# Experts' down projection on split high/low operands, three weight sets in rotation, and the first overflow tile as a ninth step

**Trace summary.** One profiled execution on the slowest core, in us unless ns is written; L12 is line 12 of the kernel. 1 busy time (PEld: TensorE's weight loads), 2 busy tenths in 40 slices (PEclk: granted clock), 3 DMA queues, 4 the chain that ended last, 5 costly groups with the idle time before them and its releaser, 6 DMA issues.

```text
span 802.1 us, 20492 instructions
## 1 busy us (share of the span) xinstructions
PE 766.3 (96%) x8324; PEld 643.6 (80%) x8324; DVE 390.8 (49%) x781; ACT 408.2 (51%) x2111; POOL 176.3 (22%) x144
## 2 busy tenths in 40 slices
PE   4999999999999999999999999999987879999986
PEld 4888888878788888788888879788876777768664
DVE  6455455454566445646655464665552532323221
ACT  1467667874577778646777864676871100000000
POOL 4024224222223322212232321133210020000000
PEclk9999999999999999999999999999999989999999
DMA  8161223011122311111340121133206669999900
GB/s 302 54 264 55 56 82 100 28 55 54 54 67 67 107 54 54 54 52 28 110 107 28 31 60 45 55 80 86 75 3 235 239 149 388 355 354 351 345 2 12
DMA packets 42157, 94.22 MB, mean 117 GB/s; under 512 B 13006, under 2 KB 13006, under 8 KB 42064
## 3 DMA queue, kind: packets, MB, share of 16 engines
q1 hardware_dynamic: 40768, 89.77, 33.5%
q0 software_dynamic: 1296, 3.15, 1.6%
HBM read 71.90 MB, written 22.32 MB: 117 GB/s over the span
## 4 chain that ended last, share of the span: by engine, by line
PE 86%; issue 6%; ACT 3%; DMA 2%; DVE 1%; POOL 1%; POOLq 0%; SPq 0%; ACTq 0%; DVEq 0%
PE ps_proj L939 23%; PE ps_proj L953 22%; PE ps_s L970 9%; PE ps_pv L997 8%; PE ps_s L1189 7%; PE ps_pv L1200 7%; PE ps_m L1068 3%; ACT e_sb L472 3%; PE ps_m L915 2%; PE ps_m L1051 2%; PE ps_m L1018 1%; DMA slots<-x_row,slot_i 1%; DMA ctx_raw<-in_ctx_t 1%; PE ps_m L1057 1%; PE ps_m L1088 1%
## 5 line engine op out<-in xcount | busy, mean ns | idle before, releaser
L472 ACT ACTIVATE e_sb<-ps_s,nmax 128x128 f32<-128x128 f32 x1012 | 354.3, 402 | 174.3 <-DVE nmax L619 174.3
L472 ACT ACTIVATION_READ_ACCUMULATOR e_sb<-ps_s,nmax 128x1 f32 x1012 | 244.8, 242 | 0.0
L619 DVE TENSOR_REDUCE nmax<-ps_s 128x4 f32<-128x512 f32 x253 | 157.1, 684 | 71.0 <-PE ps_s L970 71.0
L382 POOL TENSOR_TENSOR v_scaled<-v_raw,rz 128x512 f32<-128x512 f32 x64 | 68.0, 1063 | 431.5 <-issue 251.7
L939 PE MATMUL ps_proj<-ctx_hi,wk_hi 128*128 128x256 f32 x512 | 148.7, 290 | 4.4 <-POOL ctx_lo L367 4.4
L939 PE MATMUL ps_proj<-ctx_lo,wk_hi 128*128 128x256 f32 x512 | 145.4, 284 | 0.0
L939 PE MATMUL ps_proj<-ctx_hi,wk_lo 128*128 128x256 f32 x512 | 145.4, 284 | 0.0
L939 PEld LDWEIGHTS ps_proj<-ctx_hi,wk_hi 128*128 128x128 f32 x512 | 98.8, 193 | 7.9 <-POOL ctx_lo L367 4.8
L953 PE MATMUL ps_proj<-wv_hi,ctx_hi 128*128 128x512 f32 x256 | 104.2, 407 | 0.0
L953 PE MATMUL ps_proj<-wv_lo,ctx_hi 128*128 128x512 f32 x256 | 99.9, 390 | 0.0
L953 PE MATMUL ps_proj<-wv_hi,ctx_lo 128*128 128x512 f32 x256 | 99.7, 390 | 0.0
(11 more groups left out here) (144 smaller groups left out, 733.7 us busy)
## 6 DMA issues: line engine op xcount, KB each, us to landing
w<-in_w SPq DMA_DIRECT2D x18, 2048.0 KB, 9.7
slots<-x_row SPq DMA_DIRECT2D x32, 513.0 KB, 6.6
ctx_raw<-in_ctx_t SPq DMA_DIRECT2D x32, 512.0 KB, 4.1
xs<-slots SPq DMA_DIRECT2D x9, 513.0 KB, 5.2
wqkv<-in_wqkv_t SPq DMA_DIRECT2D x1, 3072.0 KB, 14.6
b<-in_b SPq DMA_DIRECT2D x9, 256.0 KB, 11.5
wkv_raw<-in_wk SPq DMA_DIRECT2D x1, 1024.0 KB, 5.5
wq_sb<-in_wq SPq DMA_DIRECT2D x1, 1024.0 KB, 7.9
```

Source lines behind the costliest of these rows:

```text
L382: nc.gpsimd.tensor_tensor(out=v_scaled[:, t % 2, :].rearrange("p (h d) -> p h d", d=DH), in0=v_raw[:, t % 4, :].rearrange("p (h d) -> p h ...
L472: last = nc.scalar.activation(e_sb[:, t % 2, h * L:(h + 1) * L], banks[k][:, g, :], ACT.Exp, bias=nmax[:, t % 2, h:h + 1], scale=1.0, accu ...
L619: nc.vector.tensor_reduce(nmax[:, t % 2, :].rearrange("p (g k) -> p k g", k=G)[:, k, :], banks[k][:, :, :], AX, ALU.max, negate=True).then ...
```

**Old kernel.**

| what | before |
|---|---|
| time, median of 3 runs | 809.51 us (809.28 to 814.27) |
| the profiled execution's own time | 803.84 us |
| its span in the profile | 802.1 us |
| PE (TensorE matmul) busy | 766.3 us, 96% of the span |
| DVE (VectorE) busy | 390.8 us, 49% |
| ACT (ScalarE) busy | 408.2 us, 51% |
| POOL (GpSimd) busy | 176.3 us, 22% |
| granted TensorE clock, mean | 0.995 |

**Computes.**

```python
x = x + _L0_xattn_ref(_layernorm(x), ctx_1024, ctx_1024, ...)
x = x + _L0_attn_ref(_layernorm(x), w_qkv, b_qkv)
x = x + _L0_ffn_ref(_layernorm(x), Wr, br, W1, b1, W2, b2)

def _L0_ffn_ref(x, Wr, br, W1, b1, W2, b2):   # 512 tokens, D 512, H 1024, E 8 experts
    tokens = x.reshape(-1, d)
    probs = softmax(tokens @ Wr + br)
    expert = argmax(probs)
    max_prob = take_along_axis(probs, expert)
    h = relu(einsum('td,edh->teh', tokens, W1) + b1)
    y = einsum('teh,ehd->ted', h, W2) + b2
    return take_along_axis(y, expert) * max_prob
```

**Patch.** The down projection of a step is computed from a high and a low part of the hidden rows and of W2: high by high, high by low and low by high, 24 fp32r matmuls in place of 8 float32 ones. ScalarE copies the weights and the hidden rows to fp32r tiles, VectorE subtracts these from the originals to get the low parts, in halves. Each of three weight sets has semaphores of its own, and the sets rotate over the steps; the third is loaded ahead of the experts, around the local heads' transfers. The first overflow tile is step nine of the same straight sequence, and the loop is left for further ones.

```diff
+        w2_low = [place(f"w2_low{i}", [P, J, D], F32R, at[f"w2_{i}"]) for i in range(3)]
+        w2_hi = [place(f"w2_hi{i}", [P, J, D], F32R, at["wo_sb"] + i * 4 * J * D) for i in range(2)]
+        h_hi = place("h_hi", [P, J, P], F32R, at["v2d"])
...
+        h_low = place("h_low", [P, J, P], F32R, at["h_t"])
...
             for s in range(2):
                 load_up(s, s, up_in[s])
                 load_down(s, s, down_in[s])
+            load_up(2, 2, up_in[2])
             local_heads(NB - 1)
+            load_down(2, 2, down_in[2])
             sp.wait_ge(scattered, NB * 16)
             for k in range(3):
                 load_slots(k, k * CAP, xs_in[k])
...
-            with sp.If(n_over > 0):
-                e = sp.value_load(plan_i[0:1, 0:1], min_val=0, max_val=E - 1)
-                load_up(2, e, o_w_in)
-                load_down(2, e, o_w_in)
-                tile = sp.value_load(plan_i[0:1, OVER:OVER + 1], min_val=0, max_val=E * CAP - 1)
-                load_slots(3, tile, o_xs_in)
-            for k in range(2, E):
-                s = k % 2
-
-                sp.wait_ge(ht_ready, 2 * (k - 1))
-                if k > 2:
-                    sp.wait_ge(y_out[1 - s], 16 * ((k - 1) // 2))
+            tile = sp.value_load(plan_i[0:1, OVER:OVER + 1], min_val=0, max_val=E * CAP - 1)
+            load_slots(3, tile, o_xs_in)
+            over_e = sp.value_load(plan_i[0:1, 0:1], min_val=0, max_val=E - 1)
+            for k in range(3, E + 1):
+                e = k if k < E else over_e
+
+                sp.wait_ge(ht_ready, 2 * (k - 2))
+                load_up(k % 3, e, up_in[k % 3])
+
+                sp.wait_ge(y_ready, k - 2)
+                load_down(k % 3, e, down_in[k % 3])
+                if k < E:
+                    sp.wait_ge(y_out[(k - 3) % 2], 16 * ((k - 1) // 2))
                     load_slots(k % 3, k * CAP, xs_in[k % 3])
-                load_up(s, k, up_in[s])
-
-                sp.wait_ge(y_ready, k - 1)
-                load_down(s, k, down_in[s])
...
             for k in range(E):
                 pool.wait_ge(y_ready, k + 1)
                 store_y(k % 3, k % 2).then_inc(y_out[k % 2], 16)
+            pool.wait_ge(y_ready, E + 1)
+            store_y(3, 0).then_inc(y_out[0], 16)
...
+            def split_w2(k):
+
+                act.wait_ge(down_in[k % 3], k // 3 * 32 + 32)
+                wait(act, y_done, k - 1)
+                for i in range(2):
+                    some = slice(4 * i, 4 * i + 4)
+                    nc.scalar.activation(w2_hi[k % 2][:, some, :], w2_sb[k % 3][:, some, :], ACT.Copy
+                                         ).then_inc(w2_high, 1)
+
+            def split_hidden(k):
+
+                for i in range(2):
+                    some = slice(4 * i, 4 * i + 4)
+                    act.wait_ge(h_made, 2 * k + i + 1)
+                    nc.scalar.activation(h_hi[:, some, :], h_t[:, some, :], ACT.Copy).then_inc(h_high, 1)
+
+            act.wait_ge(x1n_ready, 2 * NB)
+            split_w2(0)
+            act.wait_ge(scattered, NB * 16)
+            for k in range(E + 1):
+                if k < E:
+                    split_w2(k + 1)
+                split_hidden(k)
...
+            def low_hidden(k, i):
+
+                some = slice(4 * i, 4 * i + 4)
+                dve.wait_ge(h_high, 2 * k + i + 1)
+                nc.vector.tensor_tensor(h_low[:, some, :], h_t[:, some, :], h_hi[:, some, :].bitcast(F32), ALU.subtract
+                                        ).then_inc(ht_ready, 1)
+
+            def low_w2(k):
+
                 for i in range(2):
...
+                    some = slice(4 * i, 4 * i + 4)
+                    dve.wait_ge(w2_high, 2 * k + i + 1)
+                    nc.vector.tensor_tensor(w2_low[k % 3][:, some, :], w2_sb[k % 3][:, some, :],
+                                            w2_hi[k % 2][:, some, :].bitcast(F32), ALU.subtract).then_inc(w2_split, 1)
...
-            for k in range(E + 1):
-                if k < E:
+            low_w2(0)
+            for k in range(E + 2):
+                if k <= E:
                     take_x(k)
                 if k:
-                    take_y((k - 1) % 2, (k - 1) % 3, k - 1, down_in[(k - 1) % 2], (k + 1) // 2 * 32, (k - 1) // 2 * 16)
-                if k < E:
-                    take_hidden(k % 2, k, up_in[k % 2], k // 2 * 32 + 32)
+                    low_hidden(k - 1, 1)
+                    if k <= E:
+                        low_w2(k)
+                    take_y((k - 1) % 3, (k - 1) % 3 if k <= E else 3, (k - 1) % 2, k - 1, down_in[(k - 1) % 3],
+                           (k - 1) // 3 * 32 + 32, (k - 1) // 2 * 16)
+                if k <= E:
+                    take_hidden(k % 3, k % 2, k, 0, up_in[k % 3], k // 3 * 32 + 32, h_made)
+                    low_hidden(k, 0)
+                    take_hidden(k % 3, k % 2, k, 1, up_in[k % 3], k // 3 * 32 + 32, h_made)
...
-            def down(s, k, arrived, count):
-
-                pe.wait_ge(arrived, count)
+            def down(k):
+
                 wait(pe, y_ready, k)
                 for j in range(J):
                     if j % 4 == 0:
+                        pe.wait_ge(w2_split, 2 * k + j // 4 + 1)
                         pe.wait_ge(ht_ready, 2 * k + j // 4 + 1)
-                    last = mm(ps_pv[:, :, :].rearrange("p g l -> p (g l)"), h_t[:, j, :], w2_sb[s][:, j, :],
-                              start=j == 0, stop=j == J - 1)
+                    for i, (h, w) in enumerate(((h_hi, w2_hi[k % 2]), (h_hi, w2_low[k % 3]), (h_low, w2_hi[k % 2]))):
+                        last = mm(y_bank, h[:, j, :], w[:, j, :], start=j == i == 0, stop=j == J - 1 and i == 2)
                 last.then_inc(y_done, 1)
...
-            for k in range(E + 1):
+            for k in range(E + 2):
                 if k < E:
                     transpose_x(k % 3, k, xs_in[k % 3], k // 3 * 16 + 16)
+                elif k == E:
+                    transpose_x(3, E, o_xs_in, 16)
                 if k:
-                    down((k - 1) % 2, k - 1, down_in[(k - 1) % 2], (k + 1) // 2 * 32)
-                if k < E:
-                    up(k % 2, k, up_in[k % 2], k // 2 * 32 + 32)
+                    down(k - 1)
+                if k <= E:
+                    up(k % 3, k % 2, k, up_in[k % 3], k // 3 * 32 + 32)
             n_over = pe.value_load(plan_i[0:1, 2 * OVER:2 * OVER + 1], min_val=0, max_val=OVER)
-            with pe.If(n_over > 0):
-                with pe.Fori(0, n_over) as i:
+            with pe.If(n_over > 1):
+                with pe.Fori(1, n_over) as i:
...
```

More of the change, by code:

```diff
@@ L202, in program @@
             "oh_ready", "pref_done", "plan_ready", "xf_ready", "scattered"))
-        up_in = [sem("up_in0"), sem("up_in1")]
-        down_in = [sem("down_in0"), sem("down_in1")]
+        up_in = [sem(f"up_in{i}") for i in range(3)]
+        down_in = [sem(f"down_in{i}") for i in range(3)]
+        w2_high, w2_split, h_made, h_high = (sem(n) for n in ("w2_high", "w2_split", "h_made", "h_high"))
         xs_in = [sem("xs_in0"), sem("xs_in1"), sem("xs_in2")]
@@ L450, in _ @@
                 store_y(k % 3, k % 2).then_inc(y_out[k % 2], 16)
+            pool.wait_ge(y_ready, E + 1)
+            store_y(3, 0).then_inc(y_out[0], 16)
             n_over = pool.value_load(plan_i[0:1, 2 * OVER:2 * OVER + 1], min_val=0, max_val=OVER)
-            with pool.If(n_over > 0):
-                with pool.Fori(0, n_over) as i:
+            with pool.If(n_over > 1):
+                with pool.Fori(1, n_over) as i:
                     pool.wait_ge(y_ready, i + E + 1)
@@ L458, in _ @@
             for s in range(2):
-                pool.wait_ge(y_out[s], 16 * (E // 2))
+                pool.wait_ge(y_out[s], 16 * ((E + 2 - s) // 2))
         @block.scalar
@@ L858, in take_x, with take_hidden, take_y @@
                 nc.vector.tensor_copy(xs_t[:, :, :], ps_m4).then_inc(xst_ready, 1)
-            def take_hidden(s, k, w, w_count):
+            def take_hidden(s, banks, k, i, w, w_count, made):
                 dve.wait_ge(w, w_count)
-                for i in range(2):
[L864 to L870, removed]
+                dve.wait_ge(ht_done, 2 * k + i + 1)
+                for j in range(4 * i, 4 * i + 4):
+                    last = nc.vector.tensor_scalar(h_t[:, j, :], ps_s[2 * banks + i][:, j % 4, :],
+                                                   b1_sb[s][:, j:j + 1], 0.0, ALU.add, ALU.max)
+                last.then_inc(made, 1)
+            def low_hidden(k, i):
[4 more added lines that the diff above has]
+            def low_w2(k):
+                for i in range(2):
+                    some = slice(4 * i, 4 * i + 4)
+                    dve.wait_ge(w2_high, 2 * k + i + 1)
+                    nc.vector.tensor_tensor(w2_low[k % 3][:, some, :], w2_sb[k % 3][:, some, :],
+                                            w2_hi[k % 2][:, some, :].bitcast(F32), ALU.subtract).then_inc(w2_split, 1)
+            def take_y(s, x, y, k, w, w_count, stores):
```

(64 more changed lines are left out.)

**Forecast.** The prediction took the experts' stage from 663 us on to be bound by TensorE, matmuls end to end. Savings of 15.6 us less 4 us of added costs gave about 12 us less: 797.5 us, range 791 to 806.

**After the run.** Run time went down by 1.6%.

| what | before | after |
|---|---|---|
| time, median | 809.88 us (4 runs) | 796.62 us (4 runs, 794.61 to 798.34) |
| the profiled execution's own time | 803.84 us | 794.61 us |
| its span | 802.1 us | 792.9 us |
| matmuls on TensorE | 8324 | 8396 |
| VectorE busy | 390.8 us | 441.8 us |

The change makes the kernel 13.3 us shorter: the ratio of the times is 0.984, with a 95% interval of 0.980 to 0.988.

A forecast was written before the change was run, and what follows sets the result against it.

The forecast's parts named there:

- shorter products: Experts' down projection: 24 rounded products take 5.5 us instead of 6.87, 1.35 us less in each of nine steps, 12.2 us.
- ninth step without a loop: First overflow tile after step 8: run as a straight step of 14.45 + 1.5 us, it saves 2.7 us.
- the last store: End of the kernel, at the last store: about 0.7 us less.
- later start: Before the experts: third weight set, 2 MB ahead of the local heads' store, holds that store up by 1 to 3 us.
- small stalls of the new split work: Experts' steps: hidden half ready some 2.9 us after its matmuls, nearly hidden behind 3.2 us of TensorE work; 1 us allowed.
- the late weights: Experts' steps: 5.2 MB in 13.1 us needs 397 GB/s, at the top of what the stage shows; 1 us more.
- The way in which it could have come out slower: Experts' steps: late second weight half makes ScalarE's split delay the hidden copy, 2.9 us or more each; 823 us, chance 0.08.

**Why the prediction held, and which of its terms were off.**

The prediction was 12 us less, 797.5 us, from shorter products, a ninth step without a loop and a little at the last store, and against them a later start and small stalls of the new split work. Measured are 13.3 us less, 796.62 us.

**The main cause is TensorE's time for the down projection.** A step of the experts is bound by TensorE, end to end, before and after. In a step, eight float32 products of 512 columns took 6.87 us, and 24 products of rounded high and low parts of the same shape take 5.55 us, 0.231 us each, so nine steps save 9 x 1.32 = 11.9 us. With the float32 products put back into the changed kernel it took 809.82 us, 13.2 us more; with the third weight set loaded late in both, the split products were worth 805.88 - 793.75 = 12.1 us. The forecast had 12.2, from the 0.23 us that the same kind of product costs in the V projection of the same kernel. Three products for one are cheaper here: 0.69 us against the 0.86 us of a float32 product.

**The straight ninth step was worth a little more than the 2.7 us forecast.** From the end of the eighth down projection to the end of the overflow's, the kernel before took 17.15 us. With float32 products in a straight step it is 14.02, 3.1 us less, since no transposes stand between them any more: they were done a step earlier, and no register, copy and wait of a loop's start remain. The 0.4 us above the forecast are those transposes (0.44 us), which it had counted in the straight step. With the straight step and the rotation alone, float32 products and a late third set, the kernel took 805.88 us, 0.996 of the kernel before (0.994 to 0.998), 3.9 us less. The 0.8 us above the 3.1 are not attributed. The rotation of three sets had no term in the forecast; no run has it alone.

**The saving at the last store was the step of the forecast that missed.** It was put at 0.7 us. From the end of VectorE's last operation to the store's issue it was 0.81 us before (797.04 to 797.85) and is 0.80 after (788.08 to 788.88): nothing was gained, although a small operation of GpSimd ahead of the store fell away. The lines of the kernel before, then those of the changed one:

```profile
795.56 0.69 DVE L876 TENSOR_TENSOR y<-ps_pv,b 128x512 f32<-128x512 f32 x1 [5.85 <-PE ps_pv L1200]
796.29 0.75 DVE L877 SCALAR_TENSOR_TENSOR y<-y,xs 128x512 f32<-128x512 f32 x1
797.13 0.19 POOL L455 TENSOR_TENSOR turn<-power 128x1 f32<-128x1 f32 x1 [15.46 <-DVE y L877]
797.85 1.00 POOL L431 DMA_INDIRECT out<-y,xs  x1 [0.53 <-issue]
```

```profile
787.33 0.75 DVE L921 SCALAR_TENSOR_TENSOR y<-y,xs 128x512 f32<-128x512 f32 x1
788.88 0.98 POOL L435 DMA_INDIRECT out<-y,xs  x1 [11.05 <-DVE y L921]
```

**The later start was under-sized, and one part of it was not foreseen.** The forecast gave the early load of the third set 1 to 3 us, because the local heads' store stands behind it, and the sum took 2 of them. Loading that set late again made the changed kernel 2.9 us faster (793.75 us, though the two intervals overlap) and the one with float32 products 3.9 us faster (805.88 against 809.82, intervals apart). The trace shows two parts. The first is the foreseen one: the local heads' reload is issued 4.66 us behind their store instead of 3.23, because 2 MB more lie ahead of the store, and from the store to the addition that uses the reloaded heads it takes 1.7 us longer. The Trainium skill says, in "DMA: Bandwidth & Descriptors", under "Queues, rings and completion order", that each transfer engine consumes the descriptors of a ring in order. That agrees with the 1.4 us longer store behind the weights. The second part, which the forecast did not have, is TensorE's clock. In all six profiled executions TensorE waits for the norm of the reloaded rows; behind waits of 1.6 us the router's eight matmuls take 1.1 to 1.2 us at a granted clock of 0.86 to 1.00, and behind waits of 3.1 to 4.5 us, which the early load brings, 1.9 us at 0.50. From the norm to the last scatter that makes 8.9 us against 7.9 with the late load, 1.0 us more. Together these are 2.7 us. In the pair with float32 products the same two parts are 1.5 and 1.1 us; a further 1.6 us lie in a projection of the local attention (5.46 us against 3.84, at a granted clock of 0.83 against 1.00) that began 8.6 us before the third set's load was issued. So the load did not cause it, and some of the 3.9 us may be chance.

**The split work stays hidden, but narrowly.** It was allowed 1 us, and the late weights another 1 us. On the chain only 0.26 us show, in the last step. ScalarE needs 3.7 us and VectorE 4.5 for a weight set, against steps of 13.1 us. The forecast had 4.2 and 4.7 us; the smaller operations from which it took them, 1.14 us for a copy of 128x1024 and 0.69 us for a subtraction of 128x512, give 4.6 and 5.5 us when scaled up, and the large operations came out cheaper than either. The Trainium skill gives, in "VectorE: DVE Perf Modes", under "The TRN2 errata", a formula for float32 additions of two tensors, with 2291 ns measured at 2048 elements. The subtraction of that size takes 2285 ns in the trace. The low part of the hidden rows is ready 0.3 to 1.2 us ahead of its use. In five of the steps ScalarE's split waits for the weights, and in the tightest it starts 2.1 us behind the down projection, with the copy of the hidden rows behind it.

**The way in which it could have come out slower is real.** The forecast named late weights: ScalarE works in program order, so a split that waits for W2 keeps the hidden rows' copy waiting, and with it TensorE. With W2 issued behind the store of an earlier result, the kernel took 811.85 us, 15.2 us more, with TensorE waiting 8.9 us for the hidden low parts and the granted clock at 0.96 in the middle of the stage. Four steps grew by 13.0 us together; the rest is, in its profile, in the main a slower first up projection, which the moved load does not touch. The changed kernel avoids this by its order of transfers, with 0.3 to 1.2 us of room: at 13.1 us a step, transfers run at 353 to 410 GB/s from 697 to 759 us, the rates that the forecast called the top of this stage.

**That the number came out so near is in part luck.** The terms as measured, 11.9 us for the products and 3.1 for the ninth step, less 2.7 for the start and 0.3 for the split, make 12.0 us, against 13.3 (10.0 to 16.1 by the interval) in the times. The forecast had 0.7 us too much at the store, 0.3 too much for the products and 0.7 too little for the start; 0.4 too little for the ninth step and 1.7 too much for the stalls made up for them.

**What to carry to other kernels.**

Where a stage is bound by TensorE's float32 products, a profile that already has rounded products of the same shape gives the price of three for one, and the time per step follows from it directly. Look then at the engine that makes the operands: a copy that waits for a transfer, ahead of a copy that the next matmul needs on the same engine, turns a late load into a stall of TensorE. A load that is moved forward should be checked against the small transfers that it now precedes: here a weight set loaded early, 2 MB of it ahead of a 256 KB store, cost about 3 us, 1.4 of them in the store itself.

**What was not expected of the hardware.**

Each kernel keeps TensorE busy with 84 filler matmuls, whose results nothing uses, while the last rows are scattered, and then waits for the first token tile. The first up projection behind that wait is the same work in all six profiled executions, and it was slower where TensorE had stood longer. The line of the chain for it, in the run with the late third set:

```profile
666.93 8.93 PE ps_s L1241 x64
```

TensorE had waited 0.4 us in the changed kernel and 0.7 in the kernel before, and the first up projection took 7.41 us at a granted clock of 1.00; it had waited 1.4 us in the three runs with the late set or float32 products, and it took 8.93 to 9.04 us (granted clock 0.88 from 664 to 678 us); it had waited 2.2 us in the run with W2 behind the store, and it took 10.14 us (0.76). The lower of the clock's two levels, 1.2 GHz, thus cost 1.5 to 2.7 us in this place, behind waits of 1.4 to 2.2 us.

The length of one wait does not decide it alone. In the run with W2 behind the store, the down projection took 7.2 us behind a wait of 1.92 us, with the granted clock at 0.56 from 709 to 712 us, and 5.6 us behind one of 2.17 us, with the clock at 1.00:

```profile
708.26 0.47 PE L1255 MATMUL ps_pv<-w_hi,h_hi 128*128 128x512 f32 x1 [1.92 <-DVE h_low L903]
...
740.50 0.47 PE L1255 MATMUL ps_pv<-w_hi,h_hi 128*128 128x512 f32 x1 [2.17 <-DVE h_low L903]
```

Nor do waits account for every fall of the clock ahead of the experts. These are windows of the changed kernel (us from and to, length, PE busy, granted clock, DMA share, GB/s):

```profile
614.00:624.00 10.00, 7.47 (x49) 0.83 1.02 369
624.00:646.00 22.00, 18.68 (x210) 1.00 0.89 314
646.00:656.00 10.00, 4.97 (x21) 0.63 1.05 326
656.00:664.00 8.00, 8.00 (x62) 0.82 0.61 108
```

The kernel before has 1.00, 1.00, 0.66 and 1.00 in these windows. In the first of them TensorE waits 1.1 and 0.8 us ahead of the same matmuls in all six profiled executions; three of them have 0.83 there and three 1.00, and the cause stays open. The higher clock of the kernel before goes with its short profiled span; timed executions of it, at mean clocks of 0.982 to 0.991, have spans of 805.4 to 811.9 us.
